# Decoder kernel: where the first self attention splits its value weights, its low parts and its router weights

## The chip, the cores and the metric

One Trainium2 chip, one program on its 8 cores (two dies, cores 0 to 3 and 4 to 7). Every core has five engines with queues of their own: PE (TensorE, matrix products), DVE (VectorE), ACT (ScalarE), POOL (GpSimd) and SP (SyncE, which here only issues DMAs). They meet through semaphores alone. The metric is the device time of one execution in microseconds on the slowest core; lower is better.

## The reference

Two decoder layers on x of 2 x 512 x 512 in float32. Each layer is: layer norm and causal self attention, layer norm and attention over a context of 1024 rows, layer norm and a mixture of 8 experts of which 2 are taken. The change lies in the first self attention:

```python
q = (x @ wq).reshape(B, S, H, D)      # H = 16 heads of D = 32
k = (x @ wk).reshape(B, S, H, D)
v = (x @ wv).reshape(B, S, H, D)
q = apply_rope(q); k = apply_rope(k)  # x1*cos - x2*sin, x1*sin + x2*cos
scores = einsum('bqhd,bkhd->bhqk', q, k) / sqrt(D) + causal
out = einsum('bhqk,bkhd->bqhd', softmax(scores), v).reshape(B, S, E)
return out @ wo
```

and beside it prepares the router weights, which the two mixtures use hundreds of microseconds later.

## The kernel before

Core i works on batch element i // 4 and, in the end, on 128 of its 512 rows; in the first layer each core computes all 512 rows (four tiles of 128). No core waits for another.

**Numbers in two parts.** A float32 operand of PE is kept as a high part (a copy rounded to fp32r) and a low part (the float32 number less the high part). `product` (L459) makes a product of 128x512 out of 4 blocks of 3 matmuls each (high by high, high by low, low by high), so 12 matmuls. Weights land in RAW in float32; `split_hi` (DVE, L434, a CAST) or `split_hi_act` (ACT, L441) writes the high part to WR, `split_lo` (L448, a subtraction on DVE or POOL) the low part.

**The stretch of the change** is the beginning, from the layer norm up to the first scores. PE makes eight products in the order q0 q1 k0 k1 q2 q3 k2 k3 (`SRC0`, each one block of 128 output columns, transposed: columns by 512 positions), then three of the four row tiles of v (`a0_pe_v`), then the score maxima of head pair 0 (`a0_pe_max`, L756 and L757), the fourth tile of v, the turn of the maxima (`a0_pe_turn`, L765), the maxima of pair 1, and then the loop over the 8 head pairs.

Each of the four pairs n (q0 q1, k0 k1, q2 q3, k2 k3) is rotated like this. DVE multiplies each of the two products by the cosines (L642) and by the sines (L643), two passes per product, out of PSUM. POOL subtracts (L660) and adds (L661) the four results: both halves of the pair need both products. ACT copies each sum to SRC as its high part (L671). DVE writes the low part (`lo(n)`, L632, two subtractions whose two inputs lie in SBUF). SP stores each product's two parts to DRAM (L691) as soon as its low part is there, and after the first four stores have landed it loads head pairs 0 and 1 back in stacked form into QS and KS (`a0_stack_sp`, L707 and L709, six DMAs per head pair). Only then come the stores of products 4 to 7, then (`a0_sp`) the row of negated maxima of pair 0 (`a0_rows_sp`, L721), then stack 2, the weights X0k, stack 3, the row of pair 1, and so on: SP's queue is in order, and so are all others.

In the kernel before DVE does lo(n-1) behind the rotation of pair n. Behind the rotation of pair 0 it also casts the whole high part of the value weights A0v (128x2048) and calls `router_split` (L1236): two casts (L1240) and two subtractions (L1244) of 128x32. POOL writes the low part of A0v behind its sums for pair 0. Behind lo(3) DVE sets the ones beside the values in V0 (L651); ACT's evictions of the v tiles (`a0_act_v`, L679) wait for that. V0 lies over the buffers of VB in which pairs 1 and 3 are rotated.

DVE then reduces the maxima (`a0_dve_max`, L839, six for a head pair) and negates them (L845, L847); PE turns them, ACT copies them to MR (L918), and SP sends them (L721) to the two last rows of the stack.

Of the kernel before, what the change touches and what calls it, by code (L numbers as in the profile page):

```python
# [86 lines left out]
def blocks_of(chunk):  # L87
    return 2 if chunk.startswith("F1d") else KB
# [20 lines left out]
def decoder(nc, a, out, counts):  # L109
    with ExitStack() as ctx:  # L110
# [5 lines left out]
        def sem(name):  # L116
            if name not in sems:
                sems[name] = ctx.enter_context(nc.semaphore(name))
            return sems[name]
# [119 lines left out]
        def mark(name, key, by=1):  # L239
            counts.mark(name, key, by)  # L240
            return sem(name), by

        def when(name, key):
            return sem(name), counts.value(name, key)
# [27 lines left out]
        def bank(key):  # L272
            return PS[bank_of[key]]
# [4 lines left out]
        def filled(key):  # L278
            return when(f"filled{bank_of[key]}", key)
# [6 lines left out]
        def freed(key):  # L286
            return when(f"freed{bank_of[key]}", key)
# [22 lines left out]
        def raw_place(chunk):  # L310

            if chunk.startswith("F1d"):
                n = number(chunk)
                return f"d{n % 2}", (CT[:, :, :], MR[:, 0:2, :])[n % 2], f"F1d{n - 2}" if n >= 2 else None
            if not chunk.startswith("F1"):
                place = HOMES[chunk][1]
                return place, land(place), home_before(chunk, 1)
            n = number(chunk)
            place = F1_RAW[n]
            before = [m for m in range(n) if F1_RAW[m] == place]  # L320
            if place >= 2:
                return place, VB[:, 2048 * (place - 2):2048 * (place - 1)].rearrange("p (k n) -> p k n", k=KB), f"F1h{before[-1]}" if before else None
            return place, RAW[:, place], f"F1h{before[-1]}" if before else LAST_HOMES[place]

        def slot_free(chunk):

            if not chunk.startswith("F1"):
                before = home_before(chunk, 0)
                return last_use[before] if before else None
            n = number(chunk)  # L330
            if chunk.startswith("F1d"):
                if 1 <= n < 4:
                    return last_use["X1o"]
                return last_use[f"F1d{n - 4}"] if n >= 4 else None
            if n >= len(F1_SLOTS):
                return last_use[f"F1h{n - len(F1_SLOTS)}"]
            if F1_SLOTS[n] >= SLOTS:

                return "X1", "s", NH - 1 - 4 * (SLOTS + 1 - F1_SLOTS[n]), 1
            return last_use[("A1o1", "X1q")[n]]  # L340

        def slot_view(chunk):
            if chunk.startswith("F1d"):
                return (SRC[:, 2:4], XT[:, :, 0:2, 0:S], F1_DOWN[:, :, 0:2], F1_DOWN[:, :, 2:4])[number(chunk) % 4]
            s = F1_SLOTS[number(chunk) % len(F1_SLOTS)] if chunk.startswith("F1") else HOMES[chunk][0]
            return WR[:, s] if s < SLOTS else (QS, KS)[s - SLOTS][:, :, :].rearrange("p (h k) n -> p h k n", h=2)
# [4 lines left out]


        ON_POOL = ("X1o", "F1h0", "F1h1", "F1h2", "F1d0")
        ON_SCALAR = ("X1k", "X1v", "X1ki", "A1kv", "A1q0", "A1q1", "X1vi", "A1o0", "A1o1")

        def hi_sem(chunk):
            if chunk in ON_POOL:
                return "w_hi_p"
            return "w_hi_a" if chunk.startswith(("F0", "F1")) or chunk in ON_SCALAR else "w_hi"

# [3 lines left out]
        def lo_sem(chunk):  # L364
            on_vector = chunk.startswith(("F0", "F1")) or chunk == "X1q" or chunk in ON_SCALAR
            return "w_lo_v" if on_vector and chunk not in ON_POOL else "w_lo"
# [4 lines left out]
        def raw_sem(chunk):  # L371
            return f"{'rawi' if by_index(chunk) else 'raw'}{raw_place(chunk)[0]}"
# [45 lines left out]
        def columns(part):  # L418
            return slice(0, 512) if part is None else slice(part * P, (part + 1) * P)
# [8 lines left out]
        def split_hi(eng, chunk, part=None):  # L428
            n, cols = blocks_of(chunk), columns(part)
            src = raw_place(chunk)[1]  # L430
            eng.wait_ge(*when(raw_sem(chunk), chunk))
            if slot_free(chunk):
                eng.wait_ge(*filled(slot_free(chunk)))
            eng.tensor_copy(slot_view(chunk)[:, 0, 0:n, cols], src[:, :, cols]).then_inc(  # L434
                *split_mark(hi_sem(chunk), chunk, part))

        def split_hi_act(act, chunk):
            act.wait_ge(*when(raw_sem(chunk), chunk))
            if slot_free(chunk):
                act.wait_ge(*filled(slot_free(chunk)))  # L440
            act.activation(slot_view(chunk)[:, 0, 0:blocks_of(chunk)], raw_place(chunk)[1], ACT.Copy).then_inc(  # L441
                *split_mark(hi_sem(chunk), chunk, None))

        def split_lo(eng, chunk, part=None, hi_whole=False):
            n, cols = blocks_of(chunk), columns(part)
            eng.wait_ge(*when(hi_sem(chunk), chunk if part is None or hi_whole else (chunk, part)))
            dst, hi = slot_view(chunk)[:, 1, 0:n, cols], slot_view(chunk)[:, 0, 0:n, cols].bitcast(F32)
            eng.tensor_tensor(dst, raw_place(chunk)[1][:, :, cols], hi, ALU.subtract).then_inc(  # L448
                *split_mark(lo_sem(chunk), chunk, part))
# [125 lines left out]
        PAIRS0 = [(T, mp) for mp in range(2) for T in "qk"]  # L575
# [22 lines left out]
        def rope(n, i):  # L598

            if n % 2 == 0:  # L600
                return PB[:, i, :]
            return NB[:, i - 6, :] if i >= 6 else vflat[:, (i - 2) * 512:(i - 1) * 512]
# [19 lines left out]
        def a0_qkv_dve(v):  # L622
            cos, sin = PB[:, 0, :], PB[:, 1, :]
            v.wait_ge(*when("rope0_in", 0))

            def lo(n):

                T, mp = PAIRS0[n]
                for h in range(2):
                    m = SRC0.index((T, 2 * mp + h))  # L630
                    v.wait_ge(*when("rope_hi", m))
                    v.tensor_tensor(SRC[:, m % 4, 1, :], rope(n, 6 + h), SRC[:, m % 4, 0, :].bitcast(F32),  # L632
                                    ALU.subtract).then_inc(*mark("src_lo", m))

            for n, (T, mp) in enumerate(PAIRS0):
                if n > 1:

                    v.wait_ge(*when("rope_sum", 2 * (n - 2) + 1))
                for h, (c, s_) in enumerate(((2, 4), (5, 3))):
                    key = ("A0", T, 2 * mp + h)  # L640
                    v.wait_ge(*filled(key))
                    v.tensor_tensor(rope(n, c), bank(key), cos, ALU.mult)  # L642
                    v.tensor_tensor(rope(n, s_), bank(key), sin, ALU.mult).then_inc(*frees(key))  # L643
                if n:
                    lo(n - 1)
                if n == 0:
                    split_hi(v, "A0v")
                    router_split(v)
            lo(len(PAIRS0) - 1)

            v.memset(V0[:, :, :, 32:64], 1.0).then_inc(*mark("v0_ones", 0))  # L651

        def a0_qkv_pool(pool):
            for n, (T, mp) in enumerate(PAIRS0):
                for h in range(2):
                    pool.wait_ge(*freed(("A0", T, 2 * mp + h)))
                if n > 1:

                    pool.wait_ge(*when("src_lo", 2 * (n - 2) + 1))
                pool.tensor_tensor(rope(n, 6), rope(n, 2), rope(n, 3), ALU.subtract).then_inc(*mark("rope_sum", 2 * n))  # L660
                pool.tensor_tensor(rope(n, 7), rope(n, 4), rope(n, 5), ALU.add).then_inc(*mark("rope_sum", 2 * n + 1))  # L661
                if n == 0:
                    split_lo(pool, "A0v")

        def a0_qkv_act(act):
            for n in range(len(SRC0)):
                act.wait_ge(*when("rope_sum", n))
                if n >= 4:

                    act.wait_ge(*when(f"src_stored{n % 4}", n - 4))  # L670
                act.activation(SRC[:, n % 4, 0, :], rope(n // 2, 6 + n % 2), ACT.Copy).then_inc(*mark("rope_hi", n))  # L671
            act.wait_ge(*when("v0_ones", 0))
            for t in range(NT - 1):
                a0_act_v(act, t)
# [2470 lines left out]
```

## Time and profile before

| | us |
|---|---|
| runs of the kernel | 709.8, 751.08, 706.89 (median 709.8) |
| profiled execution, its own time | 708.81 |
| its span on core 6, the slowest | 707.1 |
| spans of the cores 0 to 7 | 702.1, 694.8, 694.7, 701.9, 698.3, 704.2, 707.1, 700.5 |
| busy on core 6: PE, DVE, ACT, POOL | 631.8, 510.1, 350.9, 181.3 |

The profile is of core 6. Its times count from the start of the span. PE is busy for 89% of it, with modelled ends; its clock was granted at 0.944 of full speed in the mean. The own time of the execution is 1.7 us more than the span of its slowest core. The stretch that the change touches ends at about 61 us.

### The profile page before, as it was taken

Reading aid. Unit: us, or ns where it says so; the run is one execution under the profiler, and the core shown is the slowest. Engines: PE = TensorE matmul, PEld = TensorE weight load, DVE = VectorE, ACT = ScalarE, POOL = GpSimd, SP = SyncE. Lnnn points to the kernel's source line nnn. Section 1 sums busy time; section 2 is a strip of 40 time slices with the busy share of each in tenths; the row PEclk is TensorE's granted clock in tenths of the full one; section 3 lists DMA queues with packets and bytes.
Section 4 is the critical chain, followed back from the end, with each engine's and each line's share of the span. In section 5 each row is a group of like instructions: output and inputs, shape, how many; then the busy total and the mean of one; then the engine's idle time right before and its main releaser. Section 6 shows DMA issues by size and latency. Waiting matters only on the chain.

```text
span 707.1 us, 9565 instructions; the slowest of 8 cores (694.7 to 707.1 us)
## 1 busy us (share of the span) xinstructions
PE 631.8 (89%) x3321; PEld 476.0 (67%) x3330; DVE 510.1 (72%) x830; ACT 350.9 (50%) x516; POOL 181.3 (26%) x143
## 2 busy tenths in 40 slices
PE   7978987999999978686999899978879999999998
PEld 3855443577887866465887777766856766677676
DVE  6895463565636877856999889988875666885594
ACT  6022363650222524354886767772534752764572
POOL 5752033131314211600001324407200001763000
PEclk8997797899999999898999999999987999999999
DMA  7468769411205033589999999984522229771642
GB/s 214 120 189 251 178 180 269 137 58 57 76 0 149 16 133 102 202 243 315 326 333 331 319 341 332 324 302 120 202 113 60 60 90 249 213 224 37 262 150 74
DMA packets 51159, 130.01 MB, mean 184 GB/s; under 512 B 6616, under 2 KB 26616, under 8 KB 41640
## 3 DMA queue, kind: packets, MB, share of 16 engines
q1 hardware_dynamic: 44792, 99.51, 46.3%
q0 software_dynamic: 4304, 26.22, 11.3%
q10 hardware_dynamic: 2016, 3.67, 1.4%
q8 instruction: 27, 0.44, 0.3%
q14 instruction: 20, 0.16, 0.1%
HBM read 110.84 MB, written 18.35 MB: 183 GB/s over the span
## 4 chain that ended last, share of the span: by engine, by line
PE 46%; DVE 17%; DMA 15%; issue 11%; POOL 5%; ACT 3%; SPq 3%; ACTq 0%; POOLq 0%; DVEq 0%
PE PSUM L459 29%; DMA RAW<-weights_in 6%; DVE WR L448 3%; DMA QS<-MR 3%; PE PSUM L476 3%; PE PSUM L790 2%; DMA ROW<-weights_in 2%; POOL f_rows_in L1456 2%; DMA ROW<-weights_in,more_i 2%; DVE XT L486 2%; DMA RAW<-weights_in,more_i 1%; PE PSUM L756 1%; DVE WR L434 1%; PE PSUM L2282 1%; PE PSUM L778 1%
## 5 line engine op out<-in xcount | busy, mean ns | idle before, releaser
L459 PE MATMUL PSUM<-WR,XT 128*128 128x512 f32 (+1 forms) x744 | 182.2, 397 | 12.7 <-DVE XT L486 11.4
L459 PEld LDWEIGHTS PSUM<-WR,XT 128*128 128x128 f32 x744 | 139.2, 196 | 44.2 <-issue 15.7
L459 PE MATMUL PSUM<-WR,SRC 128*128 128x512 f32 x336 | 82.7, 399 | 0.0
L448 POOL TENSOR_TENSOR WR<-RAW,WR 128x2048 fp32r<-128x2048 f32 (+1 forms) x18 | 57.9, 3231 | 65.7 <-DVE WR L434 65.4
L459 PEld LDWEIGHTS PSUM<-WR,SRC 128*128 128x128 f32 x336 | 62.7, 191 | 13.6 <-issue 1.0
L839 DVE TENSOR_REDUCE nmx<-PSUM 128x1 f32<-128x384 f32 (+3 forms) x48 | 28.1, 598 | 37.9 <-PE PSUM L757 37.3
L448 DVE TENSOR_TENSOR WR<-RAW,WR 128x2048 fp32r<-128x2048 f32 (+1 forms) x24 | 48.8, 2052 | 1.7 <-ACT WR L441 1.6
L441 ACT ACTIVATE WR<-RAW 128x2048 fp32r<-128x2048 f32 x20 | 38.2, 1912 | 18.4 <-DMA RAW<-weights_in 10.1
L476 PE MATMUL PSUM<-ident,PB 128*128 128x128 f32 x252 | 36.0, 276 | 12.5 <-ACT PB L542 6.2
L481 ACT ACTIVATE XT<-PSUM 128x512 fp32r<-128x512 f32 x49 | 27.7, 595 | 38.9 <-PE PSUM L476 38.5
L459 PE MATMUL PSUM<-KS,XT 128*128 128x512 f32 x168 | 41.0, 393 | 1.6 <-DVE XT L486 1.6
L476 PEld LDWEIGHTS PSUM<-ident,PB 128*128 128x128 f32 x252 | 28.7, 141 | 19.4 <-DVE PB L527 5.5
L459 PE MATMUL PSUM<-XT,WR 128*128 128x512 f32 (+1 forms) x192 | 39.6, 365 | 0.0
L930 ACT ACTIVATE PB<-PSUM 128x512 f32<-128x512 f32 (+2 forms) x48 | 24.4, 521 | 30.0 <-PE PSUM L779 29.8
L550 POOL TENSOR_TENSOR rs<-rs,small 128x1 f32<-128x1 f32 x18 | 13.0, 724 | 101.1 <-DVE rs L521 91.2
L486 DVE TENSOR_TENSOR XT<-PSUM,XT 128x512 fp32r<-128x512 f32 x49 | 32.2, 683 | 7.0 <-ACT XT L481 6.9
L459 PEld LDWEIGHTS PSUM<-KS,XT 128*128 128x128 f32 x168 | 31.0, 188 | 8.8 <-issue 2.6
L459 PEld LDWEIGHTS PSUM<-XT,WR 128*128 128x128 f32 x192 | 32.9, 190 | 5.8 <-issue 0.3
L778 PE MATMUL PSUM<-QS,KS 128*128 128x512 f32 (+3 forms) x64 | 25.4, 435 | 9.6 <-DMA QS<-MR 9.5
L756 PE MATMUL PSUM<-KS,QS 128*128 128x128 f32 (+3 forms) x64 | 26.3, 461 | 6.5 <-DMA KS<-k_hl 5.7
L756 PEld LDWEIGHTS PSUM<-KS,QS 128*128 128x128 f32 x64 | 15.0, 237 | 21.5 <-issue 13.9
L1169 ACT ACTIVATE PB<-PB 128x512 f32<-128x512 f32 x12 | 7.6, 631 | 43.9 <-DVE PB L1064 43.9
(351 smaller groups left out, 1312.1 us busy)
## 6 DMA issues: line engine op xcount, KB each, us to landing
RAW<-weights_in SPq DMA_DIRECT2D x35, 1024.0 KB, 8.1
Q<-weights_in SPq DMA_DIRECT2D x6, 1024.0 KB, 8.3
AO<-weights_in SPq DMA_DIRECT2D x5, 1024.0 KB
CT<-ctxT_in SPq DMA_DIRECT2D x17, 256.0 KB, 4.4
ROW<-weights_in SPq DMA_DIRECT2D x4, 1024.0 KB, 10.2
f_rows_in<-idle_rows SPq DMA_DIRECT2D x2, 1920.0 KB, 13.8
QS<-f_rows_in SPq DMA_DIRECT2D x15, 256.0 KB, 10.3
k_hl<-SRC SPq DMA_DIRECT2D x14, 256.0 KB, 3.4
```

What stands on the lines that cost most here:

```text
L441: act.activation(slot_view(chunk)[:, 0, 0:blocks_of(chunk)], raw_place(chunk)[1], ACT.Copy).then_inc(*split_mark(hi_sem(chunk), chunk, None))
L448: eng.tensor_tensor(dst, raw_place(chunk)[1][:, :, cols], hi, ALU.subtract).then_inc(*split_mark(lo_sem(chunk), chunk, part))
L459: ins = pe.matmul(dst, lhs(l, kb), rhs(r, kb), start=first and kb == 0 and n == 0, stop=last and kb == blocks - 1 and n == 2)
L476: ins = pe.transpose(ps[:, g * P:(g + 1) * P], src[:, g * P:(g + 1) * P], ident[:])
L481: act.activation(dst, grid(bank(key)), ACT.Copy).then_inc(*mark("hi", key))
L486: v.tensor_tensor(dst, grid(bank(key)), hi.bitcast(F32), ALU.subtract).then_inc(*frees(key))
L756: pe.matmul(ps[:, first:first + n], QS[:, slot(x, jj), i * P:n], KS[:, slot(x, jj), 0:n], start=True, stop=False)
L778: pe.matmul(ps[:, cols], KS[:, slot(x, jj), k], QS[:, slot(x, jj), q], start=True, stop=False)
L790: ins = pe.matmul(bank(key)[64 * jj:64 * jj + 64, kt * P:S], V0[:, kt, 2 * x + jj, :], pb_slot(x, n)[:, score_cols(n, jj)], start=kt == 0, ...
L839: v.tensor_reduce(dst, src, AX.X, ALU.max).then_inc(*frees(key))
L930: act.activation(score_rows(n, pb_slot(x, n)), score_rows(n, bank(key)), ACT.Exp, scale=A0_SCALE).then_inc(*frees(key))
L1456: pool.indirect_dma_start(XD, bass.IndirectOffsetOnAxis(ap=spot_i[:, n:n + 1], axis=0), PB[:, 4 + t, :], None).then_inc(*mark("rows_sent", ...
```

## The change

The value weights' high part moves from DVE (behind pair 0's rotation) to ACT (behind the high parts of q0 and q1); their low part moves from POOL (behind pair 0's sums) to DVE (behind pair 2's rotation). The router weights are split there too. lo(0) and lo(1) move between the two products of the rotation of pairs 1 and 2. lo(2) stays behind pair 3's rotation. The ones of V0 are set before lo(3), behind a wait for POOL's last sum. A0v joins the list of chunks that ACT splits, which moves its semaphores with it. SP's queue and PE's are the same.

```diff
-        ON_SCALAR = ("X1k", "X1v", "X1ki", "A1kv", "A1q0", "A1q1", "X1vi", "A1o0", "A1o1")
+        ON_SCALAR = ("A0v", "X1k", "X1v", "X1ki", "A1kv", "A1q0", "A1q1", "X1vi", "A1o0", "A1o1")
...
                 for h, (c, s_) in enumerate(((2, 4), (5, 3))):
+                    if h and n in (1, 2):
+                        lo(n - 1)
                     key = ("A0", T, 2 * mp + h)
                     v.wait_ge(*filled(key))
                     v.tensor_tensor(rope(n, c), bank(key), cos, ALU.mult)
                     v.tensor_tensor(rope(n, s_), bank(key), sin, ALU.mult).then_inc(*frees(key))
-                if n:
-                    lo(n - 1)
-                if n == 0:
-                    split_hi(v, "A0v")
+                if n == 2:
+                    split_lo(v, "A0v")
                     router_split(v)
-            lo(len(PAIRS0) - 1)
-
+                if n == 3:
+                    lo(2)
+            v.wait_ge(*when("rope_sum", 7))
             v.memset(V0[:, :, :, 32:64], 1.0).then_inc(*mark("v0_ones", 0))
+            lo(3)
...
                 pool.tensor_tensor(rope(n, 7), rope(n, 4), rope(n, 5), ALU.add).then_inc(*mark("rope_sum", 2 * n + 1))
-                if n == 0:
-                    split_lo(pool, "A0v")
...
                 act.activation(SRC[:, n % 4, 0, :], rope(n // 2, 6 + n % 2), ACT.Copy).then_inc(*mark("rope_hi", n))
+                if n == 1:
+                    split_hi_act(act, "A0v")
```

## Rows read from the trace of the kernel before

**Rows 1.** Chain of waits, core 6: start, duration, piece of the chain.

```profile
30.65 2.69 issue
42.93 2.80 DMA k_hl<-SRC
48.27 3.40 DMA KS<-k_hl
60.75 0.82 SPq L721
...
111.42 8.96 DMA QS<-MR
```

**Rows 2.** Timeline, core 6, 16 to 34 us: start, duration, engine, line, operation.

```profile
16.46 22.28 PE L459 MATMUL PSUM<-XT,WR 128*128 128x512 f32 x96
22.06 0.68 DVE L642 TENSOR_TENSOR PB<-PSUM,PB 128x512 f32<-128x512 f32 x1
...
23.85 0.68 DVE L643 TENSOR_TENSOR PB<-PSUM,PB 128x512 f32<-128x512 f32 x1
24.67 1.29 POOL L660 TENSOR_TENSOR PB<-PB 128x512 f32<-128x512 f32 x1
25.92 1.29 POOL L661 TENSOR_TENSOR PB<-PB 128x512 f32<-128x512 f32 x1
26.00 0.63 ACT L671 ACTIVATE SRC<-PB 128x512 fp32r<-128x512 f32 x1 [11.75 <-POOL PB L660]
...
27.45 1.23 DVE L434 CAST WR<-RAW 128x2048 fp32r<-128x2048 f32 x1 [2.92 <-DMA RAW<-weights_in]
...
28.76 4.61 POOL L448 TENSOR_TENSOR WR<-RAW,WR 128x2048 fp32r<-128x2048 f32 x1 [1.55 <-DVE WR L434]
28.89 4.62 DVE L1244 TENSOR_TENSOR router_w<-router_raw,router_w 128x32 fp32r<-128x32 f32 x2
```

**Rows 3.** Timeline, core 6, 47 to 65 us.

```profile
47.73 2.36 DVE L632 TENSOR_TENSOR SRC<-AO,SRC 128x512 fp32r<-128x512 f32 x2
...
50.47 1.76 DVE L651 MEMSET VB<- 128x2048 f32 x1 [0.38 <-issue]
...
51.72 0.47 PE L756 MATMUL PSUM<-KS,QS 128*128 128x128 f32 x1 [4.82 <-DMA KS<-k_hl]
...
52.27 1.57 ACT L679 ACTIVATE VB<-PSUM 128x512 f32<-128x512 f32 x3 [2.90 <-DVE VB L651]
...
55.79 3.87 PE L459 MATMUL PSUM<-WR,XT 128*128 128x512 f32 x12
...
59.50 0.60 PE L765 MATMUL PSUM<-ident,MS 128*4 128x128 f32 x4
60.14 0.59 ACT L918 ACTIVATE MR<-PSUM 4x512 f32<-4x512 f32 x1 [6.29 <-PE PSUM L765]
...
61.47 3.31 DVE L839 TENSOR_REDUCE nmx<-PSUM 128x2 f32<-128x256 f32 x6 [4.22 <-PE PSUM L757]
```

**Rows 4.** Stretches, core 6: busy us of each engine (count), PE clock, DMA share, GB/s.

```profile
38.60:46.90 8.30, 8.30 (x37) 6.56 (x35) 8.30 (x12) 1.90 (x3) 5.55 (x4) 1.00 0.55 201
46.90:51.70 4.80, 0.01 (x1) 0.00 (x0) 4.13 (x4) 1.26 (x2) 1.81 (x2) 0.92 0.94 196
51.70:55.70 4.00, 3.98 (x15) 2.77 (x15) 2.93 (x6) 1.57 (x3) 0.00 (x0) 0.50 1.05 273
```

**Rows 5.** Costliest groups of the page: busy, mean ns, idle before and its releaser.

```profile
L448 DVE TENSOR_TENSOR WR<-RAW,WR 128x2048 fp32r<-128x2048 f32 (+1 forms) x24 | 48.8, 2052 | 1.7 <-ACT WR L441 1.6
L441 ACT ACTIVATE WR<-RAW 128x2048 fp32r<-128x2048 f32 x20 | 38.2, 1912 | 18.4 <-DMA RAW<-weights_in 10.1
```

**Rows 6.** The tile SRC, 20 to 60 us: duration in ns, least, median, most.

```profile
L632 DVE TENSOR_TENSOR SRC<-PB,SRC x4: 672/1222/1780, 35.8 to 45.8; 128x512 fp32r<-128x512 f32 x4
```

**Rows 7.** Spans and clocks of the cores.

```profile
core 2: 694.7 us, clock 0.953
...
core 6: 707.1 us, clock 0.944
```

## The prediction

> **What bounds the kernel now.** Read the chain of waits first. In the stretch of the change it runs through DVE, then a store, the loads of the stacks, and only then PE. It holds 2.69 us of "issue" at 30.65, in which DVE does nothing that anyone needs; the landing of k1's store, 2.80 us from 42.93; the landing of pair 0's stack at 51.67; and the row DMA's issue at 60.75 [rows 1]. Then the timeline, to see why DVE is late. The rotation of q0 and q1 ends at 24.53. DVE then waits for A0v's landing and casts it at 27.45; POOL's low part runs from 28.76 to 33.37, and beside it two DVE subtractions of 32 columns take 4.62 us together [rows 2]. k0 was ready long before: eight products in 22.28 us are 2.785 each from 16.46 [rows 2], so k0 is filled at 24.8, k1 27.6, q2 30.4, q3 33.2, k2 36.0, k3 38.7. So DVE begins with k0 about 8.6 us late. Last the stretches: PE works without a gap to 46.9, stands for 4.8 us for the stack, and its clock then falls to 0.50 (1.2 GHz) after having been 1.00 in the busy stretch before [rows 4, 3]. The maxima and the fourth product of v follow at that level; this product takes 3.87 us [rows 3], against 8.30 / 3 = 2.77 at full clock [rows 4].
>
> **One behaviour that the sum needs.** A DVE subtraction of 512 columns with both inputs in SBUF took 672 ns at least and 1780 at most [rows 6]; the router's subtractions outlasted the whole POOL instruction beside them [rows 2]. Rotation passes, with one input in PSUM, start every 0.6 us whatever POOL does (four from 22.06 to 24.53). So a two-input pass of DVE and a pass of POOL exclude each other, and whoever waits goes next.
>
> **The change, step by step** (core 6; "lo q0" is the low part of q0).
>
> Unchanged to 24.5. DVE rotates k0 24.9 to 26.1. ACT's high part of q0 is ready at 26.63, but POOL's addition runs to 27.2 [rows 2]: lo q0 27.2 to 27.8. High part of q1 27.9: lo q1 to 28.5, k1's rotation 28.6 to 29.8. The casts on DVE (1.23 + 0.26) and the router's 4.62 are gone from here, the two low parts (1.2) are come in.
>
> ACT copies A0v 27.9 to 29.8 (1912 ns a time [rows 5], the landing at 27.45). It is queued ahead of the high part of k0, which can't start before POOL has subtracted. POOL, now free of A0v, takes pair k0 k1 29.9 to 32.4 (1.25 a pass), ACT's high parts are ready at 31.8 and 33.1. So the cast costs nothing; if the landing came over 1.3 us later it would push k0's high part back.
>
> DVE rotates q2 30.4 to 31.6 (PE's pace), lo k0 32.4 to 33.0, lo k1 33.2 to 33.8, q3 33.8 to 35.0. **lo k1, which frees the stores that pair 0 needs, is at 33.8 instead of 42.93**, 9.1 earlier. The store lands at 36.6; twelve stack DMAs go out at 0.47 each until 42.2; pair 0's stack lands 8.74 after lo k1, as before (51.67 less 42.93 [rows 1]), at 42.5. SP has nothing else queued then.
>
> DVE writes A0v's low part 35.0 to 37.1 (2052 ns [rows 5]). PE wants it at 38.7: 1.6 us of cover. POOL's pass for q2 q3, ready at 35.1, is held to 37.1; it runs to 38.3 and 39.7. The router's four small instructions fall between these. Their cost is bounded by 0.5 us (nothing beside them) and by two POOL passes of 1.29 more [rows 2]. I take them as held, since the nearest row is their own subtraction, held by a POOL pass: done at 40.3. The Trainium skill, "SBUF — State Buffer", section "Who interferes with whom", says that casts too can take the pair of ports shared with GpSimd, in two-port modes, which speaks against moving the router split beside POOL's sums; by it the sum is the one I take, and were small casts and subtractions free of it, the rival "unheld" below.
>
> DVE rotates k2 and k3 40.3 to 42.7; lo(2) with POOL's subtraction between, 42.7 to 45.2; POOL's last addition 45.2 to 46.4. The new wait (rope_sum 7) stands ahead of the ones of V0: these 46.5 to 48.2 (1.76 [rows 3]); lo(3) 48.2 to 49.4. Queued behind the wait are DVE's maxima and, through the ones, ACT's evictions of v. The stores of k2 and k3 go out by 50; they are needed for head pair 4 only.
>
> PE: three v products 38.7 to 46.9, as before. Then the maxima of pair 0 at 46.9 instead of 51.72. The fifth wants the bank of the third v tile, which ACT evicts 48.2 to 49.8 (1.57 for three [rows 3]). The maxima end at about 50.9 on PE and, six reductions in 3.31 us [rows 3] from 49.4, at 52.7 on DVE, negated 53.1. The fourth v product at full clock 50.9 to 53.7 (2.77), the turn to 54.15, ACT 0.59: **the row DMA goes out at 54.8 instead of 60.75, 6.0 us earlier**. PE's longest gap on the way is 1.3 us, so I keep the clock of [rows 4], first row. What is late next is DVE and the evictions, no longer the stack.
>
> From there on, every load on SP's queue, each split and each product is released by work that stands behind this row DMA, so all of it moves by 6.0; I know of no start-up load that it meets later, since A0o has landed and X0k is issued behind the row. Sum: 707.1 - 6.0 = 701.1 for the span, plus 1.7 around it, 702.8, from the profiled 708.81. That execution is 1.0 below the shown median; the undisturbed runs lie at 706.89 to 709.8. Predicted: 703.
>
> **Rivals.**
>
> *Unheld.* The router's pieces pass beside POOL. DVE is free at 37.6, k3 is rotated by 40.0, the ones end at 45.5, lo(3) at 46.7; PE itself is the bound: maxima 46.9 to 49.3, fourth v product to 52.1, row DMA at 53.2, 7.6 us gained, 701. For it: the casts took 0.26 in all, so they may slip in. Against it: [rows 2], held subtractions. 0.13.
>
> *Clock stays low.* The short gap at 48 to 50 is enough for the clock to fall. Then the last maxima and the fourth v product (3.87) run at 1.2 GHz: maxima end 51.1, product 55.0, row DMA 56.1, 4.7 gained, 704. Against: the drop in [rows 4] came after a gap of 4 us. 0.13.
>
> *Does nothing at the end.* The time is that of the slowest of 8 cores, which span 694.7 to 707.1 [rows 7] although they run the same program. If what makes one core slow (row DMAs that land late) swallows the gain, as when they wait for weights whose transfer needs its time anyway, the time is 708.8. Against: those loads are issued by the same queue behind the same row. 0.11.
>
> *Slower: row DMAs that meet large transfers.* Eight row DMAs of 8 KB stand on PE's path. One landed 8.96 us after issue [rows 1], that of pair 0 in 2.5 (60.75 to 63.26, where PE's scores start). With PE faster early, the rows may be issued while weights or context are in flight which they missed before. Each new meeting costs up to 6.5. One cancels the gain (+0.5), two make 715.8. It decides from the second on. For it: the spread of the cores, 12.4 us. Against: their order on SP is fixed, and both move together. 0.10.
>
> *Luck the other way*: the slowest core loses fewer of these meetings or spells of low clock than core 6 did, 3 to 6 us on top: 697 to 700. 0.08.
>
> **Numbers.** My forecast of 6.0 us gained has 0.45; its own range is 701 to 705. The range of 697.5 to 708.5 takes in both other prices and most of the luck, and leaves out the slower case and half of the zero case. A measurement of this kernel can tell about 2% (14 us) from no change. Faster by more needs over twice the gain: 0.03. Slower by more, two further meetings on top: 0.02. Within 2%: 0.95.
>
> **What would show each step.** lo k1 at about 34 and the first stack DMA at 36.6 to 37; A0v's low part on DVE in 2.1 us before 38.7 with PE's first v product unmoved; the router's four instructions spread over more than 2 us with POOL sums between (held) or in 0.6 (unheld); the maxima of pair 0 on PE at 46.9 with no stack DMA as releaser; clock 1.00 from 46.9 to 55; the row DMA at 54.8. Then the distance from the row DMA to the end of the span should equal 646.3 (707.1 less 60.75) within the spread of the cores. The prediction is wrong if PE waits at 38.7 for A0v, if the row DMA is later than 57, or if that distance grows by more than 3 us.

## The result, and the profile after

The changed kernel takes 704.23 us (median of 19 runs) against 709.06 for the kernel before in the same sessions; the ratio is 0.9936 with a 95% interval of 0.991 to 0.9961, so 4.5 us gained (2.8 to 6.4). That is within 2%, and on the side that was forecast. A second session gave 0.9932 (0.9889 to 0.9975). The profiled execution took 705.98 us (708.81 before); its slowest core is now core 2 with a span of 704.2, and the eight spans are 691.9 to 704.2. The ratios leave out executions slowed by a lower granted clock on a die, and the last column of the table below takes only those in which every core had 0.93 or more.

The chain of waits of the kernel after, core 2, in the stretch that was changed (start, duration, piece):

```profile
37.79 1.28 DVE router_w L1242 x2
39.13 1.05 issue
40.19 0.18 DVE router_w L1246
...
42.89 1.62 POOL AO L662
44.51 1.70 POOL AO L663
46.22 0.48 issue
46.70 1.78 DVE VB L652
48.50 1.58 ACT VB L681 x3
...
51.06 2.82 PE PSUM L459 x12
53.88 0.45 PE PSUM L767 x4
54.35 0.60 ACT MR L920
54.96 0.82 SPq L723
```

It answers to [rows 1]. The store and the loads of the stack are gone from it. In their place stand the router's four small instructions, POOL's last sums, the ones of V0 and ACT's evictions. The first row DMA goes out at 54.96 (before: 60.75 on core 6, 60.03 on core 2). The timeline of the same core, answering to [rows 2] and [rows 3]:

```profile
28.87 1.92 ACT L441 ACTIVATE WR<-RAW 128x2048 fp32r<-128x2048 f32 x1 [0.71 <-DMA RAW<-weights_in]
32.86 1.37 DVE L632 TENSOR_TENSOR SRC<-AO,SRC 128x512 fp32r<-128x512 f32 x2
35.51 2.28 DVE L448 TENSOR_TENSOR WR<-RAW,WR 128x2048 fp32r<-128x2048 f32 x1
35.72 3.22 POOL L662 TENSOR_TENSOR PB<-PB 128x512 f32<-128x512 f32 x1 [2.89 <-issue]
37.70 1.36 DVE L1242 CAST router_w<-router_raw 128x32 fp32r<-128x32 f32 x2
38.22 0.33 SPq L709 DMA_DIRECT2D QS<-q_hl  x1
39.09 1.27 DVE L1246 TENSOR_TENSOR router_w<-router_raw,router_w 128x32 fp32r<-128x32 f32 x2
39.54 8.32 PE L459 MATMUL PSUM<-WR,XT 128*128 128x512 f32 x36
47.70 0.22 PE L758 MATMUL PSUM<-KS,QS 128*128 128x128 f32 x1
49.52 3.14 DVE L841 TENSOR_REDUCE nmx<-PSUM 128x2 f32<-128x256 f32 x6
50.12 0.50 PE L758 MATMUL PSUM<-KS,QS 128*128 128x512 f32 x1 [0.85 <-ACT VB L681]
50.87 3.01 PE L459 MATMUL PSUM<-WR,XT 128*128 128x512 f32 x12
```

k1's low part ends at 34.2 (42.93 before, core 6); the value products run without a gap into the maxima at 47.70; the only stand of PE is 0.85 us, for the eviction of the third value tile; the fourth value product takes 3.01 us (3.87 before, core 6). The stretches of PE's clock, core 2 after (busy us of PE, PEld, DVE, ACT, POOL, then the clock, DMA share, GB/s), which answer to [rows 4]:

```profile
39.50:47.70 8.20, 8.20 (x37) 6.76 (x37) 6.56 (x9) 2.00 (x4) 4.03 (x3) 1.00 0.99 220
47.70:50.90 3.20, 2.35 (x18) 1.58 (x16) 3.20 (x6) 1.57 (x3) 0.00 (x0) 1.00 0.93 355
50.90:54.90 4.00, 3.41 (x18) 2.46 (x17) 2.10 (x6) 0.55 (x2) 0.00 (x0) 1.00 0.46 172
```

On this core the clock stays at 2.4 GHz throughout, and the fourth value product takes 2.98 to 3.02 us on all eight cores of this trace. In the second trace of the same kernel (`after_again` below) that holds for six cores of eight. PE of core 0:

```profile
49.65 0.60 PE L758 MATMUL PSUM<-KS,QS 128*128 128x512 f32 x1 [1.76 <-ACT VB L681]
...
50.80 4.18 PE L459 MATMUL PSUM<-WR,XT 128*128 128x512 f32 x12
```

There PE stood for 1.76 us ahead of the fifth maximum (core 3: 1.53), the granted clock from 50.8 to 55.0 was 0.70 in the mean, and the product took 4.18 us (core 3: 4.52).

**A measure finer than the time.** The experiments differ by one or two microseconds, less than the time of the slowest of eight cores can tell. The issue of the first row DMA, averaged over the 8 cores of a trace, can: 61.27 before, 55.29 and 55.16 in two traces of the changed kernel. Two traces of one kernel differ in it by 0.1 to 0.3, and PE's first product, which no edit here touches, starts at 16.3 to 17.3 in the mean of the cores, so half a microsecond should not be read as an effect. The second figure used below is the loop: from that DMA to the last product of probabilities and values. From there to the end the means of all traces lie between 558.9 and 562.6 us. The last column goes beyond the one profiled execution: the mean span of the 8 cores, averaged over executions, subtracted from that of the kernel before in the same session (701.5, 700.0 and 697.5 us, from 14, 19 and 6 executions), with the number of executions behind it. Where there are several, its standard error is 0.4 to 1.1 us.

| kernel | first row DMA | loop | mean span | ratio to before, interval | mean span earlier by (executions) |
|---|---|---|---|---|---|
| before | 61.27 | 77.6 | 700.5 | 1 |  |
| changed | 55.29 | 80.9 | 698.8 | 0.9936, 0.991 to 0.9961 | not on record |
| changed, again | 55.16 | 77.0 | 694.3 | 0.9932, 0.9889 to 0.9975 | 5.5 (8) |
| router_alone | 60.48 | 78.4 | 701.0 | 0.9969, 0.9944 to 0.9995 | 0.7 (9) |
| values_alone | 56.72 | 78.4 | 697.0 | 0.9892, 0.9849 to 0.9934 | 5.3 (4) |
| lo_behind | 55.62 | 77.6 | 694.6 | 0.9901, 0.9839 to 0.9964 | 6.0 (5) |
| router_late | 53.66 | 80.3 | 695.1 | 0.9865, 0.9806 to 0.9925 | 8.1 (4) |
| router_late_again | 53.35 | 78.1 | 690.4 | 0.9916, 0.9841 to 0.9992 | 6.7 (3) |
| values_router_late | 57.18 | 78.2 | 695.6 | 1.0037, 0.9963 to 1.0111 | 1.9 (1) |
| before_warm | 59.29 | 76.0 | 695.4 | 0.9984, 0.9955 to 1.0012 | 2.7 (7) |
| stacks_early | 55.04 | 78.3 | 694.4 | 0.9897, 0.9848 to 0.9946 | 6.7 (7) |
| both_early | 55.13 | 78.9 | 695.8 | 0.9908, 0.9863 to 0.9954 | 4.3 (8) |
| dose12 | 67.56 | 78.8 | 707.6 | 1.0209, 1.0108 to 1.0311 | -6.9 (1) |
| warm_loop | 53.49 | 76.3 | 690.3 | 0.9873, 0.9797 to 0.9948 | 8.3 (3) |

### The profile page after: what moved, and what is told of

The parts are those of the page before. It is cut to its first block, busy times and chain, and to the rows that moved or that the text cites. A ratio compares the mean times of both kernels' runs of the same rounds, so it can differ in the third digit from the quotient of the medians.

```text
span 704.2 us, 9565 instructions; the slowest of 8 cores (691.9 to 704.2 us)
## 1 busy us (share of the span) xinstructions
PE 627.0 (89%) x3321; PEld 472.6 (67%) x3330; DVE 505.9 (72%) x830; ACT 353.3 (50%) x517; POOL 177.8 (25%) x142
## 4 chain that ended last, share of the span: by engine, by line
PE 42%; DVE 17%; DMA 16%; issue 11%; POOL 7%; ACT 4%; SPq 2%; POOLq 0%; DVEq 0%; ACTq 0%
PE PSUM L459 26%; DMA RAW<-weights_in 6%; DVE WR L448 5%; DMA QS<-MR 3%; DMA RAW<-weights_in,more_i 3%; PE PSUM L476 3%; PE PSUM L792 2%; DMA ROW<-weights_in 2%; POOL f_rows_in L1458 2%; DVE KS L448 2%; DVE XT L486 2%; DMA Q<-weights_in,more_i 1%; PE PSUM L2284 1%; PE PSUM L780 1%; PE PSUM L758 1%
## 5 line engine op out<-in xcount | busy, mean ns | idle before, releaser
L459 PE MATMUL PSUM<-WR,XT 128*128 128x512 f32 (+1 forms) x744 | 177.8, 390 | 12.6 <-DVE XT L486 11.3
L459 PEld LDWEIGHTS PSUM<-WR,XT 128*128 128x128 f32 x744 | 135.6, 190 | 43.2 <-issue 15.4
L448 POOL TENSOR_TENSOR WR<-RAW,WR 128x2048 fp32r<-128x2048 f32 (+1 forms) x17 | 53.3, 3150 | 63.7 <-DVE WR L434 63.5
L448 DVE TENSOR_TENSOR WR<-RAW,WR 128x2048 fp32r<-128x2048 f32 (+1 forms) x25 | 51.1, 2061 | 1.7 <-ACT WR L441 1.6
L441 ACT ACTIVATE WR<-RAW 128x2048 fp32r<-128x2048 f32 x21 | 40.2, 1913 | 16.3 <-DMA RAW<-weights_in 10.6
L481 ACT ACTIVATE XT<-PSUM 128x512 fp32r<-128x512 f32 x49 | 27.8, 596 | 39.8 <-PE PSUM L476 39.4
L792 PE MATMUL PSUM<-PB,VB 128*64 128x512 f32 (+3 forms) x128 | 28.4, 530 | 0.1
```

The costliest lines, as they stand in the source:

```text
L459: ins = pe.matmul(dst, lhs(l, kb), rhs(r, kb), start=first and kb == 0 and n == 0, stop=last and kb == blocks - 1 and n == 2)
L481: act.activation(dst, grid(bank(key)), ACT.Copy).then_inc(*mark("hi", key))
L792: ins = pe.matmul(bank(key)[64 * jj:64 * jj + 64, kt * P:S], V0[:, kt, 2 * x + jj, :], pb_slot(x, n)[:, score_cols(n, jj)], start=kt == 0, ...
```

## The experiments

### Which part of the change carries it

**router_alone**, the kernel before with the router split moved:

```diff
                 if n == 0:
                     split_hi(v, "A0v")
+                if n == 2:
                     router_split(v)
```

> The kernel before with one edit: the router split moves from behind pair 0's rotation to behind pair 2's; the value weights stay on VectorE (high part) and GpSimd (low part). The measure is the issue of the first row DMA, mean of the 8 cores: 61.3 us in the kernel before, 55.3 in the changed one. Theory (GpSimd's 4.6 us low part excludes every two-input pass of VectorE, whichever it is): the wait passes from the router's subtractions to the low parts of q0 and q1, k1's low part comes at 40 to 41 on core 6 instead of 42.9, row DMA 1.5 to 4 us earlier (57.5 to 60), time 0.994 to 0.998 of before. Rival (the router split by itself was the loss): VectorE gains its whole 4.6 us, k1's low part at about 38, row DMA at 55.5 or earlier, time as the changed kernel's.

Measured: 60.48, so 0.8 us, less than theory or rival gave. VectorE and GpSimd of core 2:

```profile
28.30 4.61 POOL L448 TENSOR_TENSOR WR<-RAW,WR 128x2048 fp32r<-128x2048 f32 x1 [1.16 <-DVE WR L434]
...
30.53 4.62 DVE L632 TENSOR_TENSOR SRC<-PB,SRC 128x512 fp32r<-128x512 f32 x2
...
37.48 2.38 DVE L632 TENSOR_TENSOR SRC<-AO,SRC 128x512 fp32r<-128x512 f32 x2
```

The router's subtractions are gone from beside POOL's 4.61 us, and the low parts of q0 and q1 take the wait over: two passes of 0.6 take 4.62. The rival falls. k1's low part ends at 39.9 here and the first stack DMA goes out at 42.7, but PE still stands for 1.93 us ahead of the maxima and 1.77 us ahead of the fifth, and its fourth value product runs at the low clock (5.02 us). In the mean of the cores k1's low part is 2.5 us earlier than before, the first reduction of the maxima 1.6 (51.78 against 53.39), and the fourth value product takes 4.52 us instead of 3.72: that leaves the 0.8.

**values_alone**, the kernel before with the value weights' split moved and nothing else:

```diff
                 if n == 0:
-                    split_hi(v, "A0v")
                     router_split(v)
+                if n == 2:
+                    split_lo(v, "A0v")
...
-                if n == 0:
-                    split_lo(pool, "A0v")
...
+                if n == 1:
+                    split_hi_act(act, "A0v")
```

> The kernel before with the value weights' split moved (high part on ScalarE, low part on VectorE behind pair 2) and nothing else: router split behind pair 0, low parts behind each rotation. Theory: this carries nearly all of the change. k1's low part at 36 to 37, PE stands 1 to 1.5 us at its first value product for the low part of the value weights, row DMA at 55.5 to 56.5 (mean of 8 cores; 61.3 before, 55.3 changed), time 0.992 to 0.995 of before. Rival (the three moves are each needed): row DMA later than 58.

Measured: 56.72, with PE standing 1.62 us at its first value product. 4.5 of the 6.0 us come from this part alone, as the theory said, though 0.2 outside its range (55.5 to 56.5). The time ratio, 0.9892 from four executions, is better than expected and than the changed kernel's 0.9936; the mean spans show no such lead (5.3 us earlier against 5.5), so these ratios don't order the kernels.

**lo_behind**, the changed kernel with `lo(n - 1)` back behind both products:

```diff
                 for h, (c, s_) in enumerate(((2, 4), (5, 3))):
-                    if h and n in (1, 2):
-                        lo(n - 1)
...
+                if n in (1, 2):
+                    lo(n - 1)
```

> The changed kernel with the low parts of pairs 0 and 1 put back behind the whole rotation of pairs 1 and 2. Theory: k1's low part 2 to 3 us later than in the changed kernel, hidden behind PE's value products, but the value weights' low part is pushed to 39.5 to 40.5, so PE stands for about 1 us; row DMA 0.5 to 1.5 us later than the changed kernel's 55.3. Rival (the low parts between halves do nothing): row DMA within 0.3 us of 55.3.

Measured: 55.62, 0.3 and 0.5 us behind the two traces of the changed kernel, between theory and rival and within what traces differ by. VectorE and PE of core 2:

```profile
36.22 3.38 DVE L448 TENSOR_TENSOR WR<-RAW,WR 128x2048 fp32r<-128x2048 f32 x1
39.52 0.25 DVE L1242 CAST router_w<-router_raw 128x32 fp32r<-128x32 f32 x2
39.81 0.29 DVE L1246 TENSOR_TENSOR router_w<-router_raw,router_w 128x32 fp32r<-128x32 f32 x2
```

```profile
39.70 8.41 PE L459 MATMUL PSUM<-WR,XT 128*128 128x512 f32 x36 [1.58 <-issue]
```

The theory's stand of PE is there (1.58 us), but in this order POOL's sum is over when the router's turn comes, and the four small instructions take 0.5 us instead of 2.6. The one pays for most of the other. It is also the cleanest sign that their price is POOL's and not their own.

**router_late**, the changed kernel with the router split in the head pair loop:

```diff
                 if n == 2:
                     split_lo(v, "A0v")
-                    router_split(v)
...
+                if x == 0:
+                    router_split(v)
```

> The changed kernel with the router split moved out of this stretch, into the head pair loop behind the maxima of pair 2. Theory (the router's four small instructions are held by GpSimd's sums and cost VectorE 2.6 us there, which PE then sees): first maximum reduction of VectorE about 1.8 to 2.6 us earlier, PE no longer waits at the fifth maximum, row DMA 1 to 2 us earlier than 55.3. Rival (PE alone is the bound behind 46.9): row DMA within 0.3 us of 55.3. The time of the end moves too little to tell these apart.

Measured: 53.66, 1.6 us ahead of the changed kernel, PE without any stand from the value products to the turn. PE of core 2, the fifth maximum and the fourth value product:

```profile
48.92 0.47 PE L757 MATMUL PSUM<-KS,QS 128*128 128x512 f32 x1
...
49.63 3.02 PE L459 MATMUL PSUM<-WR,XT 128*128 128x512 f32 x12
```

The product takes 3.01 or 3.02 us on every core of this trace and of the next, so no clock fell here. The theory holds; the rival that PE alone is the bound does not. The end moves with it, as far as it can be told: 0.9865. It was run again:

> router_late once more, with more rounds. First row DMA at 53.4 to 54.0 as before, 1.5 us ahead of the changed kernel. Theory: the end follows, time 0.988 to 0.992 of before (changed kernel 0.9936). Rival (its 0.9865 was a true gain beyond the row DMA): 0.987 or less again.

Measured: 53.35 and 0.9916; the 0.9865 was partly luck. The mean spans are 8.1 and 6.7 us earlier than before, the row DMAs 7.6 and 7.9.

**values_router_late**, values_alone with the router split moved into the loop:

```diff
-                if n == 0:
-                    router_split(v)
...
+                if x == 0:
+                    router_split(v)
```

> The kernel before with the value weights' split moved and the router split moved into the head pair loop; the low parts stay behind the whole rotations and the ones of V0 behind the last low part. Theory (two-input passes held by GpSimd decide): the low part of the value weights comes at 39 to 40, PE stands for 1 to 1.6 us, row DMA at 54.2 to 55.5, so 0.5 to 1.8 us later than router_late; time 0.988 to 0.994 of before. Rival (the order of low parts is worth nothing once the router is gone): row DMA at 53.4 to 54.0.

A miss: 57.18, 1.7 to 3.0 us later than expected and no better than with the router split in place (56.72): behind pair 0 it filled time in which VectorE, without it, waits for PE's k products (twice 1.43 us on core 0). VectorE of core 0:

```profile
35.91 2.38 DVE L632 TENSOR_TENSOR SRC<-AO,SRC 128x512 fp32r<-128x512 f32 x2
38.21 3.38 DVE L448 TENSOR_TENSOR WR<-RAW,WR 128x2048 fp32r<-128x2048 f32 x1
...
46.43 1.55 DVE L632 TENSOR_TENSOR SRC<-AO,SRC 128x512 fp32r<-128x512 f32 x1 [0.15 <-ACT SRC L668]
48.13 0.69 DVE L632 TENSOR_TENSOR SRC<-AO,SRC 128x512 fp32r<-128x512 f32 x1
49.20 1.76 DVE L650 MEMSET VB<- 128x2048 f32 x1 [0.38 <-issue]
```

I had counted PE's stand at the value weights (1.58 us again) but not that the ones of V0 wait for the last low part: in the mean of the cores they start at 48.9, against 47.4 in lo_behind and 47.0 in the changed kernel. Against lo_behind, which has the ones first and a router split of 0.5 us, this costs 1.6 us. So the order of the low parts and the ones is worth 3.5 us once the router is gone (57.18 to 53.66); between values_alone and the changed kernel, where the router split comes into this stretch as well, 1.4 of it show (56.72 to 55.29). The time ratio, 1.0037, missed its range too. Three of its four executions had cores at a granted clock of 0.91 to 0.92; the mean span of the fourth is 1.9 us earlier than before, where the row DMA says 4.1. One execution doesn't settle that.

### How much of it is the clock

**before_warm**, the kernel before with idle matmuls where PE stands:

```diff
             for t in range(NT - 1):
                 a0_pe_v(pe, t)
+            keep_warm(pe, (7,), 20)
             for i, heads in MAXES0:
```

> The kernel before with 20 idle matmuls of 512 columns (4.3 us at full clock, result unused) put on PE between the third value product and the first maxima, where PE stands for 4.8 us on core 6. Theory (part of the 6 us was the clock, which fell because PE stood): the maxima start no later than before, at 52.0 to 53.0 (mean of cores), the fourth value product takes about 2.8 to 3.0 us instead of 3.0 to 4.3, first row DMA 1.5 to 2.8 us earlier than before's 61.3, without any change on VectorE. Rival (the clock plays no part, VectorE's six reductions set the pace behind the maxima): row DMA within 0.5 us of 61.3.

Measured: 59.29, so 2.0 us of the 6.0 at most: the maxima start 0.4 us earlier than in the trace before (51.98 against 52.41), which idle matmuls cannot bring, so 1.6 us lie behind them. On core 2 the kernel before, and then this one:

```profile
47.00:51.40 4.40, 0.43 (x3) 0.43 (x3) 3.73 (x4) 0.94 (x2) 1.32 (x1) 0.86 1.00 224
51.40:54.30 2.90, 2.90 (x14) 2.00 (x13) 2.31 (x5) 1.58 (x3) 0.00 (x0) 0.50 0.99 285
```

```profile
47.00:51.40 4.40, 4.33 (x21) 1.84 (x21) 3.73 (x4) 0.96 (x2) 1.34 (x1) 1.00 0.91 187
51.40:54.30 2.90, 2.43 (x18) 1.72 (x17) 2.67 (x6) 1.57 (x3) 0.00 (x0) 1.00 1.02 243
```

With PE busy the clock stays at 1.00, and the fourth value product takes 2.98 to 3.02 us on seven of eight cores; on core 4, where PE still stood for 1.58 us ahead of the maxima, it took 4.95. At the end of the kernel the ratio can't tell the 2 us (0.9984); the mean span is 2.7 us earlier (7 executions against 19).

### Does the gain reach the end

The first trace of the changed kernel has a loop of 80.9 us against 77.6. If that were the change's doing, half of the gain would be given back in the loop.

> The changed kernel once more, for a second trace of 8 cores. The stretch from the first row DMA to the last product of probabilities and values of the head pair loop was 77.6 us before and 80.9 in the changed kernel (means of 8 cores, range of single cores 73 to 87); the kernels with one part of the change had 77.6 to 80.3. Theory (spread of late landing transfers, not the change): 77.5 to 79.5 this time. Rival (the change lengthens the loop by some 3 us, and so gives half of its gain back): 80 to 82 again. The row DMA should stand at 55.0 to 55.8 either way.

Measured: 77.0. The traces without an edit to the loop or to PE's idle time have 77.0 to 80.9, so the 80.9 is spread: over all traces single cores take 71 to 89 us for the loop. PE's stands for the seven later row DMAs add up to 5.7 us before and to 6.4 and 4.5 in the two traces of the changed kernel, in the mean of the cores; the rest of the spread is not explained. The mean span over executions answers without a trace: 694.5 against 700.0 in the same session, 5.5 us earlier with a standard error of 0.5, where the row DMA says 6.1. The gain arrives.

**dose12**, the changed kernel with time taken away in one place:

```diff
             for n, (T, mp) in enumerate(PAIRS0):
+                if n == 2:
+                    for k in range(18):
+                        v.memset(VB[:, 4096:4752], 0.0).then_inc(*mark("v_step", ("dose", k)))
+                        v.wait_ge(*when("v_step", ("dose", k)))
```

> The changed kernel with 18 useless memsets of 656 columns on VectorE (about 12 us in a chain) ahead of the rotation of pair 2. Theory (what VectorE loses ahead of k1's low part comes out at the end one to one, once the cover of PE's value products is used up): first maxima at about 59, first row DMA 11 to 13 us later than the changed kernel's 55.2, and the end as much later: time 1.006 to 1.012 of before. Rival (the head pair loop and what follows take a part of it up, since they are paced by transfers): row DMA as much later, but the end by 6 us or less, time below 1.003 of before.

Measured: row DMA 12.3 us later; the loop ends at 146.4 against 136.2 and 132.2, so 12.2 later in the mean: one to one so far, within the 4 us by which those two differ. The time, 1.0209, is 1.0108 or more, more than I expected. The executions behind it say why: in two of the three (724.0 and 724.33 us) cores had a granted clock of 0.90 to 0.92, as did cores 0 and 1 in its trace; the third, with 0.947 or more on every core, took 714.11. Its mean span is 6.9 us later than before's, where the row DMA is 6.3 later, and the changed kernel's was 5.5 earlier: 12.4 us for the dose of 12.3, to the accuracy of one execution. The cores 4 to 7 of the trace end only 6 to 9 us later than in the changed kernel's traces, as coarse as single traces are. The rival, 6 us or less at the end, doesn't fit; one to one does.

### Can the loop take more

**stacks_early** and **both_early**, the changed kernel with SP's queue reordered:

```diff
                 if n == 4:
-                    a0_stack_sp(sp, 0)
-                    a0_stack_sp(sp, 1)
+                    for x in range(4):
+                        a0_stack_sp(sp, x)
...
-                if 1 < x + 3 < NX:
+                if 3 < x + 3 < NX:
```

> The changed kernel with the stacks of head pairs 2 and 3 issued right behind those of 0 and 1, before the stores of products 4 to 7, instead of behind the first row DMA. Theory (in the loop the second row DMA and the maxima of pair 2 wait for these 12 DMAs and for bandwidth): the scores of pair 1 start 10 to 12 us behind the first row DMA instead of 15.8, the stretch from the first row DMA to the end of the loop shrinks by 3 to 5 us against the changed kernel's, the time by as much. Rival (X0k's 1 MB load alone makes the second row DMA late): no more than 1 us. Cost: the stores of products 4 to 7 go out up to 6 us later; if that holds ScalarE or VectorE, the first row DMA is later than 56.

both_early adds, behind the store of product 5 and instead of behind the first row DMA:

```diff
+                if n == 5:
+                    load_chunk(sp, "X0k")
```

> As stacks_early, and the load of X0k is issued behind the store of product 5 instead of behind the first row DMA. Theory (row DMAs of 8 KB land late when they meet a 1 MB transfer): the second row DMA lands within 3 us of its issue on most cores, scores of pair 1 start 8 to 10 us behind the first row DMA, and the loop is another 1 to 3 us shorter than in stacks_early. Rival (the loop is paced by PE and SP alone): the same as stacks_early within 1 us. If the first row DMA now meets X0k, it lands more than 4 us after its issue and the gain is lost.

Both missed. The first row DMA goes out as early as before (55.04, 55.13), the loop is 78.3 and 78.9. The chain of stacks_early on core 0, and what PE waited for:

```profile
54.65 8.83 DMA QS<-MR
```

```profile
63.52 0.79 PE L780 MATMUL PSUM<-QS,KS 128*128 128x512 f32 x1 [6.38 <-DMA QS<-MR]
```

An 8 KB DMA that landed in 2.5 us in the changed kernel (issued 56.37, scores at 58.88 on core 0; 2.5 on every core) now takes 8.8: PE's scores follow it by 6.3 to 8.9 us on the eight cores, and by 6.5 to 10.4 in both_early. Ahead of it on SP's queue are the stacks and, from 49.21 to 51.74, the stores of products 4 to 7 (512 KB each); which of them it waits for was not parted. The transfers were moved from behind the row to in front of it, and the wait moved from the second row to the first: the scores of pair 1 start 17.6 us behind the first row DMA on average instead of 15.8. This is the price that I had put on the slower rival, met when provoked. The loops are hardly longer than the changed kernel's all the same, so they gain elsewhere what they lose at the first row; where is open. In both_early the row DMA is 6.1 us earlier than before and the mean span only 4.3.

**warm_loop**, router_late with idle matmuls at PE's two stands early in the loop:

```diff
+                if (x, n) == (1, 0):
+                    keep_warm(pe, (2, 3, 6, 7), 8)
...
+                if (x, n) == (0, 3):
+                    keep_warm(pe, LOW, 10)
```

> router_late with idle matmuls on PE ahead of its two waits at the start of the head pair loop: 10 (2.1 us) ahead of the maxima of pair 2, 8 (1.7 us) ahead of the scores of pair 1. Theory (the clock falls between 62 and 80 us because PE stands there): no low clock in that stretch on most cores, the loop from the first row DMA to its end 1 to 2.5 us shorter than in router_late (80.3 in one trace), time 0.984 to 0.989 of before. Rival (the loop is paced by transfers there): the loop within 1 us of 78, time as router_late's. If the idle matmuls outlast the waits, the scores of pair 1 come later than 15.8 us behind the row DMA.

Core 2 of router_late_again, then of warm_loop:

```profile
60.00:80.00 20.00, 17.33 (x88) 9.34 (x87) 8.99 (x21) 7.79 (x15) 2.79 (x1) 0.83 0.73 195
```

```profile
60.00:80.00 20.00, 20.00 (x127) 11.40 (x125) 10.75 (x24) 9.08 (x18) 5.44 (x2) 1.00 0.80 215
```

The low clock is gone from 60 to 80 us on five of eight cores, and the loop takes 76.3 us, 1.8 and 4.0 less than in router_late's two traces. But before_warm, whose loop was not edited, had 76.0. The direction is the theory's, and so is that of the mean span (8.3 us earlier than before from three executions, router_late_again in the same session 6.7 from three); that the idle matmuls did it is not shown, and the ratio (0.9873) does not part it from router_late.

## Why the prediction was right

**The held passes: right, with two sizes off that cancel.** Every instruction that I had placed by the rule that a two-input VectorE pass and a GpSimd pass exclude each other fell within half a microsecond of where it was placed. Core 2 against the forecast: lo(1) 32.9 to 34.2 (32.4 to 33.8), low part of A0v from 35.5 (35.0), POOL held behind it, the router done at 40.36 (40.3), the ones at 46.70 (46.5), reductions at 49.52 (49.4), fourth value product 50.87 (50.9), row DMA 54.96 (54.8). The router's pieces cost 2.7 us (37.70 to 40.36), between the bounds of 0.5 and 3.1 from which I started, but less than the 3.2 that my times give them (37.1 to 40.3); the low part of A0v came 0.5 us late and took 2.28 us instead of 2.1. That the two meet at 40.3 is luck. By the Trainium skill, "SBUF — State Buffer", section "Who interferes with whom", casts too can take the pair of ports shared with GpSimd, in two-port modes. The trace agrees that casts can be held: the two took 1.36 us beside POOL and 0.25 without it.

**A term mis-sized: the landing of k1's store.** I took 2.80 us from [rows 1]; it took 4.0 (low part done at 34.2, first stack DMA at 38.22), and 4.2 and 3.9 in the mean of the cores in the two traces. Traffic from the weights just before is not needed for that: in dose12 it took 3.7, and on core 2 no DMA moved there from 42 to 47 us, just ahead of the stores. What I left out is k0's store of 512 KB. With the low parts between the two products of a rotation it goes out 0.6 to 0.8 us ahead of k1's, and k1's then takes 3.6 to 4.2 us (eight traces, means of the cores); with 1.7 us between them it takes 2.8 to 2.9 in five traces, but 3.5 in values_router_late. That the two stores hold each other up is likely, not shown. It cost nothing: pair 0's stack would have landed by about 44.1, an estimate from the first stack DMA's issue at 38.22 and the 5.9 us from that issue to PE's maxima on core 6 before, and the value products ran until 47.7.

**PE's products** started their value part at 39.8 in the mean of the cores (38.4 before), later than the 38.7 that I took as given from core 6. It was no stand at the value weights; PE was later from its first product on (17.34 against 16.31, in the second trace 16.67 and 39.05), within what traces of unchanged code differ by. On core 6 itself, for which I forecast 54.8, the row DMA goes out at 55.76, 5.0 us earlier than before, with the first product 1.5 us later: 37.8 us behind it instead of the forecast 38.3. The 6.0 is right in the mean of the cores, not on every one.

**What was late next: right.** DVE and the evictions behind the ones, as the chain and router_late show.

**The clock: right on core 2 and on most others.** Its size in the kernel before is 1.6 to 2.0 us (before_warm). In the changed kernel it held on 14 of the 16 cores traced. On the two others, where PE stood longest (1.76 and 1.53 us; I had written 1.3), the row DMAs went out at 56.08 and 55.96. Length alone does not part the cases: in both_early core 1 stood for 1.94 us and its product took 2.99.

**The rivals.** "Unheld" fell by 1.36 and 1.27 us of the router's pieces; what it would have given (7.6) is what router_late got (7.6 to 7.9). "Clock stays low" fell as an account of the whole, but it is what happened on those two cores. "Does nothing at the end" fell by the ratio and by the mean spans. "Row DMAs that meet large transfers" is a real mechanism, but the change doesn't set it off: the first row DMA took 2.5 us on every core, and the stands for the later ones did not grow beyond their spread (6.4 and 4.5 us against 5.7).

**The end.** 703 predicted, 704.23 measured; 6.0 us forecast, 4.5 measured, with 6.0 inside the interval. The row DMA says 6.0 and 6.1, the mean span of the second session 5.5, so the forecast gain arrives within what these measures can tell. The sign that I had named for the end came close to failing: the distance from the row DMA to the end, 646.3 before, was to grow by no more than 3 us. On the slowest core it grew by 2.9 (649.2); in the mean of the cores it went from 639.2 to 643.5, beyond the limit, and in the second trace to 639.2. The limit was narrower than the spread of one trace.

## What to carry to other kernels

A small instruction can be dear when it stands beside a long one of another engine that excludes it, as two subtractions of 32 columns took 4.62 us here. Look for a row in which a 32 column operation takes microseconds, and ask what ran beside it; then move either of the two to where the other engine waits anyway, and expect that the next two-input operation inherits the wait. Place it where its own engine has to wait in any case, and it costs nothing. When a wait on PE is removed, count the clock too, and move small urgent DMAs away from bulk ones rather than bulk ones ahead of them.

## What was not expected of the hardware

That a waiting VectorE pass and a waiting GpSimd pass take turns one for one was assumed in the prediction; its price was not: a pair of subtractions of 0.6 us took 2.38 us beside two sums of 1.25 in nearly every kernel here, while a pair alone took 1.22. Two stands of PE of much the same length can end differently: 1.76 us brought the clock down on one core (product 4.18 us), 1.94 us left it up on another (2.99 us). A DMA of 8 KB took 2.5 us where the DMA share was 0.27, and 8.8 where it was 1.07, with loads of 128 KB and stores of 512 KB issued ahead of it.
